# Bias-key logits with the 16 columns standing still, the last head's values one tile later, and a mask added by 128 rows

## The edit

It has three parts. The bias-key logits are made with the 16 columns as weights and the 1024 query columns streamed, ahead of the first chunk of projections. The result is 16 rows, ScalarE adds the constant as a bias per row while it copies them to SBUF, and eight transposes bring them to one query per partition where the products stood before. In the last head of the second attention the values of a batch, and its output product, come one tile later in the order of all three engines. The mask's matmul has 128 rows, of which 127 are zero; VectorE clears both of its operands at the start.

```diff
-    CROW = sb("constant_row", 3 * P, parts=1)
+    CROW = sb("constant_row", 3 * P + 32, parts=1)
-    MASK_ROWS_R = nc.alloc_sbuf_tensor_at("mask_rows", [1, P], F32R, offset=crow_at + 4 * P)[:, :]
+    MASK_ROWS_R = nc.alloc_sbuf_tensor_at("mask_rows", [P, P], F32R, offset=crow_at + 4 * (2 * P + 32))[:, :]
-    KROW = [sb(f"bias_key_const{a}", H3, parts=1)[:, :] for a in range(2)]
+    KCOL = [sb(f"bias_key_const{a}", 1, parts=H3)[:, :] for a in range(2)]
-    MASKB = nc.alloc_sbuf_tensor_at("mask_row", [1, B * TC], F32R, offset=x_at)[:, :]
+    MASKB = nc.alloc_sbuf_tensor_at("mask_row", [P, B * TC], F32R, offset=x_at)[:, :]
+    LT = ARENA[0:H3, c3.at:c3.at + N]
...
-                    mm(PS[0:32, 1, E:E + H3], ONES32[:, :], QK[a], start=True, stop=True).then_inc(a_gp, 1)
+                    mm(PS[0:H3, 1, E:E + 32], QK[a], ONES32[:, :], start=True, stop=True).then_inc(a_gp, 1)
...
# TensorE, cross
+                def last_turn(i, p):
+                    H = i * 2 + (p + a * H3)
+                    for n in range(NT):
+                        if n + 2 < NT:
+                            scores(n + 2, i, p)
+                        if n == 0:
+                            by_values(B - 1, i, 0, H - 1)
+                        elif n % 2 and n > 1:
+                            by_values((n - 3) // 2, i, p, H)
+                        transposes(n, H)
+                        if n == 1:
+                            out_product(B - 1, H - 1, 0)
+                        elif n % 2 == 0 and n > 2:
+                            out_product((n - 4) // 2, H, p)
+                    out_product(B - 2, H, p)
+                    by_values(B - 1, i, p, H)
+                    out_product(B - 1, H, p)
+
                 def turn(i, p, first=False, last=False):
                     H = i * 2 + (p + a * H3)
                     end = last and p
+                    if end and a:
+                        last_turn(i, p)
+                        return
...
+                for half in range(2):
+                    pe.wait_ge(n_out, 4 * (1 + a) + 2 * half + 2)
+                    for ct in range(CT):
+                        last = mm(PS[0:H3, 5 + half, :], GL[a][:, ct, :], HTF[:, ct, half * HALF:(half + 1) * HALF], start=ct == 0, stop=ct == CT - 1)
+                    last.then_inc(a_ltp, 1)
                 pe.wait_ge(a_w, a * H3 + 1)
                 pe.wait_ge(a_wv, a * (H3 // 2) + 1)
                 pe.wait_ge(a_hs, a + 1)
                 for c, (what, part) in enumerate(AHEAD):
                     chunk(a * NC3 + c, 0, what, part)
 
+                pe.wait_ge(a_lt, 2 * a + 2)
                 for i in range(NT):
-                    for ct in range(CT):
-                        mm(PS[:, 6, i * H3:(i + 1) * H3], HTF[:, ct, i * P:(i + 1) * P], GL[a][:, ct, :], start=ct == 0, stop=False)
-                    last = mm(PS[:, 6, i * H3:(i + 1) * H3], ONES_ROW, KROW[a], start=False, stop=True)
+                    last = pe.transpose(PS[:, 6, i * H3:(i + 1) * H3], LT[:, i * P:(i + 1) * P], IDENT[0:H3, 0:H3])
                 last.then_inc(a_lp, 1)
# VectorE, layer 0
-                dve.tensor_copy(MASK_ROWS_R, MASK_ROWS)
-                dve.tensor_scalar(MASKB, MASKI, 0.0, NEG, ALU.is_equal, ALU.mult).then_inc(p_mask, 1)
+                chain.link(dve.memset(MASK_ROWS_R.bitcast(F32), 0.0))
+                chain.link(dve.memset(MASKB.bitcast(F32), 0.0))
+                chain.wait()
+                dve.tensor_copy(MASK_ROWS_R[0:1], MASK_ROWS)
+                dve.tensor_scalar(MASKB[0:1], MASKI, 0.0, NEG, ALU.is_equal, ALU.mult).then_inc(p_mask, 1)
# VectorE, cross: last_turn
+                    for n in range(NT):
+                        if n + 2 < NT:
+                            row_max(n + 2, H, p)
+                        if n == 0:
+                            heads_low(B - 1, H - 1)
+                        elif n % 2 and n > 1:
+                            heads_low((n - 3) // 2, H)
+                        if n + 2 < NT:
+                            ins = reciprocal(n + 2, H, p)
+                            if n + 2 == NT - 1:
+                                ins.then_inc(a_h1, 1)
+                        probs_low(n, H)
+                        if n == 1:
+                            accumulate(B - 1, H - 1)
+                        elif n % 2 == 0 and n > 2:
+                            accumulate((n - 4) // 2, H)
+                    bias_probs(i, p, H)
+                    accumulate(B - 2, H)
+                    heads_low(B - 1, H)
+                    accumulate(B - 1, H)
# ScalarE
-                    A(KROW[r], PS[0:1, 1, E:E + H3], ACT.Copy).then_inc(a_g, 1)
+                    A(KCOL[r], PS[0:H3, 1, E:E + 1], ACT.Copy).then_inc(a_g, 1)
...
+                for half in range(2):
+                    act.wait_ge(a_ltp, 2 * a + half + 1)
+                    A(LT[:, half * HALF:(half + 1) * HALF], PS[0:H3, 5 + half, :], ACT.Identity, bias=KCOL[a]).then_inc(a_lt, 1)
...
# ScalarE, cross: last_turn
+                    for n in range(NT):
+                        if n + 2 < NT:
+                            exp(n + 2, H, p)
+                        if n == 0:
+                            heads_high(B - 1, H - 1)
+                        elif n % 2 and n > 1:
+                            heads_high((n - 3) // 2, H)
+                        probs_high(n, H)
+                    heads_high(B - 1, H)
```

More of the change, by code:

```diff
@@ L408, in build @@
     r_sel = sem("r_spread_sel")
-    a_dv, a_gp, a_g, a_bvp, a_bv, a_lp, a_lb = (sem(f"a_{x}") for x in ("dv", "g_ps", "g", "bv_ps", "bv", "l_ps", "lb"))
+    a_dv, a_gp, a_g, a_bvp, a_bv, a_ltp, a_lt, a_lp, a_lb = (
+        sem(f"a_{x}") for x in ("dv", "g_ps", "g", "bv_ps", "bv", "lt_ps", "lt", "l_ps", "lb"))
     a_cs, a_hs, a_pj, a_hi, a_lo = (sem(f"a_{x}") for x in ("ctx_split", "rows_split", "proj", "proj_high", "proj_low"))
@@ L477, in _ @@
         def _(sp):
-            for dst, src in ((CV[:, :], d["cvec"]), (CROW[:, :], d["crow"]), (MASKI, d["mask"])):
+            for dst, src in ((CV[:, :], d["cvec"]), (CROW[:, 0:3 * P], d["crow"]), (MASKI, d["mask"])):
                 sp.dma_start(dst, src).then_inc(ld_first, 16)
@@ L1443, in accumulate, with probs_low, bias_probs, last_turn @@
                     dve.tensor_tensor(rows, PS[:, 6, :].rearrange("p (k e) -> p k e", k=2), rows, ALU.add).then_inc(a_acc, 1)
+                def probs_low(n, H):
+                    dve.wait_ge(a_teh, H * NT + (n + 1))
+                    cols = slice(n % 2 * P, (n % 2 + 1) * P)
+                    dve.tensor_tensor(PT3[n // 2 % 2][1][:, :, cols], PS[:, T_BANKS[n % 2], :].rearrange("p (k n) -> p k n", k=KT3),
+                                      PT3[n // 2 % 2][0][:, :, cols].bitcast(F32), ALU.subtract).then_inc(a_tel, 1)
+                def bias_probs(i, p, H):
+                    dve.wait_ge(a_h1, H + 1)
+                    dve.tensor_copy(PBA[:, :, bass.ds(i * 2 + p, 1)].rearrange("p i h -> p (i h)"), PB[p]).then_inc(a_pb, 1)
+                def last_turn(i, p):
+                    H = i * 2 + (p + a * H3)
+                    for n in range(NT):
[18 more added lines that the diff above has]
+                    accumulate(B - 1, H)
                 def turn(i, p, first=False, last=False):
@@ L1480, in turn @@
                         if n == 7:
-                            dve.wait_ge(a_h1, H + 1)
-                            dve.tensor_copy(PBA[:, :, bass.ds(i * 2 + p, 1)].rearrange("p i h -> p (i h)"), PB[p]).then_inc(a_pb, 1)
+                            bias_probs(i, p, H)
                     if end:
@@ L1725, in heads_high, with probs_high, last_turn @@
                     A(CX3[b % 2][0], PS[:, 5, 0:T], ACT.Copy).then_inc(a_cth, 1)
+                def probs_high(n, H):
+                    act.wait_ge(a_t, H * NT + (n + 1))
+                    A(PT3[n // 2 % 2][0][:, :, (n % 2) * P:(n % 2 + 1) * P], PS[:, T_BANKS[n % 2], :].rearrange("p (k n) -> p k n", k=KT3),
+                      ACT.Copy).then_inc(a_teh, 1)
+                def last_turn(i, p):
+                    H = i * 2 + (p + a * H3)
+                    for n in range(NT):
[7 more added lines that the diff above has]
+                    heads_high(B - 1, H)
                 def turn(i, p, first=False, last=False):
@@ L1742, in turn @@
                                 heads_high(B - 1, H - 1)
-                        act.wait_ge(a_t, H * NT + (n + 1))
-                        A(PT3[n // 2 % 2][0][:, :, (n % 2) * P:(n % 2 + 1) * P], PS[:, T_BANKS[n % 2], :].rearrange("p (k n) -> p k n", k=KT3),
-                          ACT.Copy).then_inc(a_teh, 1)
+                        probs_high(n, H)
                         for c, (what, part) in todo[1:]:
```

## What the kernel has to compute

```python
# layer 0, 16 heads of 16 channels
attn = jnp.einsum('bkhd,bnhd->bhkn', q, kmat) / DH
full_mask = jnp.concatenate([attention_mask.astype(bool), jnp.ones((b, k_len), bool)], axis=-1)
attn = jnp.where(full_mask[:, None, None, :], attn, -jnp.inf)
attn = jax.nn.softmax(attn.astype(jnp.float32), axis=-1).astype(q.dtype)
...
# layer 3, called twice; 16 heads of 128 channels, 1024 queries in all
def _cross_attention(q_in, kv_in, wq, bq, wk, bk, wv, bv, wo, bo, bias_k, bias_v):
    qh = (q_in @ wq + bq).reshape(b, q_len, H, K)
    kh = (kv_in @ wk + bk).reshape(b, t, H, K)
    vh = (kv_in @ wv + bv).reshape(b, t, H, K)
    kh = jnp.concatenate([kh, jnp.broadcast_to(bias_k, (b, 1, H, K))], axis=1)
    vh = jnp.concatenate([vh, jnp.broadcast_to(bias_v, (b, 1, H, K))], axis=1)
    logits = jnp.einsum('bqhk,bthk->bhqt', qh, kh) / scale
    weights = jax.nn.softmax(logits, axis=-1)
    ctx = jnp.einsum('bhqt,bthk->bqhk', weights, vh).reshape(b, q_len, H * K)
    return ctx @ wo + bo
```

## Baseline

| | |
|---|---|
| median of 3 runs | 2037.18 us (2032.7 to 2040.3) |
| the profiled execution | 2034.81 us, span 2032.8 us |
| TensorE matmul busy | 1836.6 us, 90% |
| VectorE busy | 1398.5 us, 69% |
| ScalarE busy | 947.3 us, 47% |
| mean granted TensorE clock | 0.956 |
| granted clock, 853 to 864 us, 864 to 866 us | 0.63, 0.50 |
| granted clock, 1426 to 1432 us, 1432 to 1434 us | 0.50, 0.81 |
| 18 to 280 us: TensorE, VectorE, ScalarE busy | 238.39, 174.90, 128.42 us |
| 1926 to 1936 us: TensorE, VectorE, ScalarE busy | 5.22, 6.33, 4.61 us |

### Its profile

One profiled execution on the slowest core, in us unless ns is written; L12 is line 12 of the kernel. 1 busy time (PEld: TensorE's weight loads), 2 busy tenths in 40 slices (PEclk: granted clock), 3 DMA queues, 4 the chain that ended last, 5 costly groups with the idle time before them and its releaser, 6 DMA issues.

```text
span 2032.8 us, 30885 instructions
## 1 busy us (share of the span) xinstructions
PE 1836.6 (90%) x10128; PEld 1387.4 (68%) x10128; DVE 1398.5 (69%) x3122; ACT 947.3 (47%) x2039; POOL 530.8 (26%) x960
## 2 busy tenths in 40 slices
PE   7898998889887976699999999987999999999979
PEld 4555555633434334589888898875898889888846
DVE  6665772258777793478888787875687888878740
ACT  2544563222323323355555565553455555555531
POOL 3000001002311230143434334322333343434210
PEclk9988999989998997699999999997999999999979
DMA  3000002110200020100000000000000000000010
GB/s 137 14 3 17 1 4 101 54 49 0 83 0 1 0 84 0 32 9 22 21 13 21 8 21 13 10 14 19 9 22 14 21 12 16 21 13 11 1 42 21
DMA packets 18505, 48.40 MB, mean 24 GB/s; under 512 B 2292, under 2 KB 8823, under 8 KB 16631
## 3 DMA queue, kind: packets, MB, share of 16 engines
q1 hardware_dynamic: 18424, 47.34, 7.0%
HBM read 46.22 MB, written 1.05 MB: 23 GB/s over the span
## 4 chain that ended last, share of the span: by engine, by line
PE 51%; DVE 6%; issue 3%; ACT 3%; DVEq 0%; ACTq 0%
PE psum L980 40%; PE psum L1017 5%; PE psum L606 1%; PE psum L614 1%; ACT arena L1720 1%; DVE a_probs_low L1469 1%; DVE small L1418 1%; PE psum L937 1%; PE psum L1081 1%; DVE x_by_token L1443 0%; DVE arena L1152 0%; PE psum L1104 0%; PE psum L593 0%; PE psum L1082 0%; DVE small L1430 0%
## 5 line engine op out<-in xcount | busy, mean ns | idle before, releaser
L1814 POOL TENSOR_TENSOR arena<-arena,small 128x32 f32<-128x32 f32 x256 | 61.3, 239 | 705.3 <-DVE small L1430 705.3
L1720 ACT ACTIVATE arena<-psum,small 128x512 f32<-128x512 f32 x256 | 175.7, 686 | 133.9 <-DVE small L1424 131.4
L980 PE MATMUL psum<-a_probs_high,a_values_high 128*128 128x256 f32 x512 | 146.9, 287 | 36.5 <-issue 21.7
L1469 DVE TENSOR_TENSOR a_probs_low<-psum,a_probs_high 128x512 fp32r<-128x512 f32 x256 | 176.3, 689 | 1.6 <-ACT a_probs_high L1744 1.6
L1418 DVE TENSOR_REDUCE small<-psum 128x1 f32<-128x512 f32 x256 | 174.5, 682 | 3.7 <-PE psum L980 3.7
L1815 POOL TENSOR_SCALAR arena<-arena,small 128x480 f32<-128x480 f32 x256 | 171.0, 668 | 0.0
L1711 ACT ACTIVATE a_keys_high<-psum,arena 128x512 fp32r<-128x512 f32 x128 | 88.1, 688 | 162.5 <-PE psum L980 162.5
L1017 PE MATMUL psum<-selections,arena 128*128 128x128 f32 x1024 | 154.7, 274 | 0.0
L1905 POOL TENSOR_TENSOR arena<-arena 128x512 f32<-128x512 f32 x64 | 80.1, 1253 | 285.7 <-DVE arena L1260 218.5
L1744 ACT ACTIVATE a_probs_high<-psum 128x512 fp32r<-128x512 f32 x256 | 151.7, 593 | 3.0 <-PE psum L1017 1.5
L980 PE MATMUL psum<-a_value_weights_high,ctx_high 128*128 128x256 f32 x512 | 145.3, 284 | 0.4 <-DVE a_queries_low L1399 0.3
(11 more groups left out here) (258 smaller groups left out, 4994.8 us busy)
## 6 DMA issues: line engine op xcount, KB each, us to landing
arena<-in_wp SPq DMA_DIRECT2D x32, 257.0 KB, 2.7
arena<-in_w SPq DMA_DIRECT2D x4, 1024.0 KB, 6.1
ctx_by_channel<-in_wqt SPq DMA_DIRECT2D x2, 2048.0 KB, 11.3
ctx_by_channel<-in_wof SPq DMA_DIRECT2D x2, 2048.0 KB, 8.0
arena<-in_wo SPq DMA_DIRECT2D x32, 128.0 KB, 2.0
arena<-in_wv SPq DMA_DIRECT2D x16, 256.0 KB, 2.8
rwkv_weights<-in_rw SPq DMA_DIRECT2D x1, 3040.0 KB, 9.9
arena<-in_rw SPq DMA_DIRECT2D x1, 3040.0 KB, 9.9
```

Source lines behind the costliest of these rows:

```text
L980: ins = mm(out, x[u], y[v], start=k == 0 and j == 0, stop=k == len(lhsTs) - 1 and j == len(PARTS) - 1)
L1469: dve.tensor_tensor(PT3[n // 2 % 2][1][:, :, cols], PS[:, T_BANKS[n % 2], :].rearrange("p (k n) -> p k n", k=KT3), PT3[n // 2 % 2][0][:, : ...
L1720: A(P3[:, n % 4, :], PS[:, n % 2, :], ACT.Exp, bias=small(1, n, p), scale=SCALE3, accum_out=small(2, n, p)).then_inc(a_exp, 1)
```

## A guess before measuring

TensorE, running in program order, was taken to bound the kernel at all three places; 14.5 us (logits, net) + 7 (mask) + 3.5 (last head) = 25 us saved, giving 2012 us, range 2004 to 2021.

## On the chip

Run time went down by 1.3%.

| | before | changed |
|---|---|---|
| median | 2036.86 us (2032.7 to 2040.3, 4 runs) | 2010.9 us (2007.84 to 2011.4, 4 runs) |
| ratio, 95% interval | | 0.987 [0.9849, 0.9891] |
| span of the profiled execution | 2032.8 us | 2008.7 us |
| matmul busy, instructions | 1836.6 us, 10128 | 1813.0 us, 10064 |
| mean granted TensorE clock | 0.956 | 0.961 |

The kernel became 26.0 us faster; 2012 us was forecast, in a range of 2004 to 2021.

The account below looks back on a forecast made before the run.

Parts of the forecast that it names:

- The bias-key logits: Block ahead of both attentions' first scores: 17.8 us, replaced by eight transposes of 1.2 us each, saves 15.4 us; net part 14.5.
- The products in the idle time: Four float32 products moved ahead of each attention's first chunk, partly held by TensorE's idle time: charged 1.5 to 2 us each.
- The clock behind the block: First scores of both attentions: without the block no fall to half clock, another 1.2 us per attention, 2.4 us saved.
- The mask: 32 one-row mask matmuls: 9 to 11 us of TensorE time go, counted as 7 us, TensorE being busy 238 of 262.
- The last head: 2.46 us gap before each batch's values: one tile later, VectorE limits; about 1.2 us of each returns, 3.5 us.

## Afterwards

### Why the prediction was right, and where its steps missed

**The main cause.** The bias-key logits gave 16.0 us of the 26.0 us: with them alone the kernel took 2020.4 us against 2036.37 us, ratio 0.9919 [0.9902, 0.9935]. The old block stood in front of the first scores, with TensorE bound to its program order. It loaded 128 columns of weights to stream 16, broke its run of 128-row matmuls with 1-row matmuls, and fell to the half clock on the way; to the first scores it took 10.04 and 8.54 us. Of the new form only eight small transposes of 0.67 us in all and the waits for the copy stand there, 1.69 and 1.68 us. The forecast said 15.4 us for this step by an estimate of 1.2 us for the transposes; the profiled executions show 15.2 us with the waits. The two are near by offset: the transposes were cheaper than the estimate, a wait of 1.0 us for the copy came in with them that it left out, and the old block's own wait of 0.4 us, which it did not count either, went.

**The products in the idle time.** The forecast charged 1.5 to 2 us for each attention. In the first the products ran from 827.45 to 833.6 us, partly at half clock, and the chunks of projections started 3.6 us later behind the normalization than before. TensorE came to the chunks at full clock, and these took 2.3 us less, so the products cost 1.4 us net. In the second they took 3.61 us at full clock inside the wait, the chunks were not delayed, and they took 1.3 us less, so the charge was a gain. With the products put behind the chunks the kernel took 2018.56 us, 7.7 us above the changed one, so about half of the gain from the logits hangs on the place. Of that, 1.9 us in each attention goes with the clock: with the products behind the chunks it fell to 0.5 in the first scores, and the stretch behind them took 489.0 us and not 487.1. The Trainium skill, "TensorE: Matmul & The Clock Gate", section "LDWEIGHTS (loading the stationary operand)", has the load's time go by the columns and not by the rows. The trace leans that way, though an eighth of the columns took half the time: a load of 16 columns of 128 rows took 100 ns in the median, one of 128 columns 192 ns, and one of 128 columns with a single row 184 ns.

**The clock behind the block.** The forecast added 2.4 us, 1.2 us in each attention, because the first scores would run at full clock. They did (0.23 us from start to start, 0.43 us before). TensorE then waited 1.25 us for ScalarE's exponential before the next scores, where it had waited 0.66 us, so 0.7 us was left there. From the first scores to the last product of the projections each attention took 487.2 and 487.1 us rather than 488.9, 1.7 and 1.8 us less; with the new logits alone it was 0.5 us less. In the second attention this gain stayed. In the first it went again: from there to the next normalization the changed kernel took 48.4 us at a mean granted clock of 0.79, the kernel before 45.1 us at 0.91. So the step had the first scores right and failed in that the term would reach the end: over the two attentions almost nothing is left of it, and the better placing of the products made up for it. The first attention from its first scores to the next normalization took 535.6 to 536.5 us in the four profiled kernels with the new logits, and 534.0 to 536.6 us in the four with the old block.

What brings the clock down in front of the scores stays open. It is not the 1-row matmuls: with the constant added by 128 rows it still fell from 1.0 to 0.5 inside the block, and the kernel took 2034.02 us, 3.4 us less than 2037.4. Nor does it take the old block's 16 streamed columns: with the new products put behind the chunks, where they stream 512 columns, it fell too, in the first scores of both attentions, while with the same eight transposes and the products ahead of the chunks it stayed at 1.0.

**The mask.** The forecast was 7 us, and alone it gave 7.0 us (2029.39 us, ratio 0.9963 [0.9951, 0.9976]). The step behind it was partly wrong. It took 9 to 11 us of TensorE's time for gone and counted 7 us of it, since TensorE was busy for 238 of 262 us there. The matmuls themselves gave by estimate 9.3 us: 32 of them, and one near 18 us cost 0.09 us less ahead of its start and 0.20 us less behind it. Layer 0 passed on about all of it: the first MLP's products started 11.5 us earlier with the mask alone and 9.1 us earlier in the changed kernel. A part of both, and what goes beyond 9.3 us, may be the clock's, as the granted clock from 100 to 200 us was 0.97 in both and 0.90 before; no run separates the two. What was lost came later, by the clock: in the changed kernel the MLP's first products took 30.14 us, not 27.70, as the granted clock was 0.61 from 330 to 340 us, where they start; before, it had been 0.97 from 340 to 350 us, where they started. With the mask alone 1.1 us of the loss fell in the first attention and 2.6 us ahead of the second one's first scores. The cost is that of a changed row count: with 32 rows in the changed kernel the matmul took 502 ns again, against 516 with 1 row and 395 with 128, and the kernel 2016.57 us, 5.7 us more. Few rows among few rows cost nothing: sixteen matmuls of 17 rows in a row took 0.23 us for 256 columns each, and products of 128 rows 0.45 us for 512. The Trainium skill, "TensorEngine Tiling (Array Packing)", section "Key Properties", says that changing the tiling mode drains TensorE. If 1 row and 32 rows are both another mode than 128 rows, then by that rule 32 rows between 128 cost about what 1 row does, and the trace agrees in its times; no run shows a drain itself.

**The last head.** This step missed. It said that about 1.2 us of each gap of 2.46 us return, 3.5 us in all. With the later values alone the kernel took 2035.62 us, ratio 0.9996 [0.9987, 1.0006], so the end moved by less than that run can tell. The gap ahead of the values did shrink to 0.4 us, but 1.8 to 2.0 us of wait appeared ahead of the output products. Two tiles still take 7.3 us, since a tile takes 3.64 us on the path from VectorE's row maximum over ScalarE's exponential back to VectorE's low part and the next row maximum, and that path is as it was. This is read from the timelines; no run changed the loop itself. The forecast named VectorE as the limit behind the gap, and gave it too short a period. What the profile shows is 1.4 us less from the last product of the projections to the transposes of the bias probabilities, from the edges of that stretch and one shorter tile. It took 33.1 us in all four profiled kernels with the new order and 33.7 to 35.2 us with the old one, so only 0.6 us of it is beyond the spread. In the run with this part alone 1.3 us went again behind it, where the clock fell earlier.

**The sum.** Alone, the three parts gave 16.0, 7.0 and 0.75 us, 23.7 us, and together 26.0 us, which the interval of each allows. Forecast were 14.5, 7 and 3.5. That the total of 25 us came so near is in part luck: a missing 2.8 us in the last head and a clock term that did not reach the end stood against a placing of the products that cost about 0.1 us for both attentions and not 3 to 4 us. The mask's 7.0 us is in part luck too, as it is what 9.3 us or more at layer 0 left after falls of the clock that the forecast did not name.

### What to carry to other kernels

Where a few columns are streamed past many weights, make the few columns the weights and look for an engine's wait that can hold the products; here each of the two was worth about half. Keep the row count of neighbouring matmuls equal, with zero rows if need be, as a break in it cost 0.1 to 0.2 us on either side. Before moving an operation out of a gap, measure the period of the loop on the other engines: when it equals the period that the gap is part of, expect the gap only to move, as it did here.

### What was not expected of the hardware

- The row count matters by being different, not by being small: 1 row 516 ns, 32 rows 502 ns, 128 rows 395 ns for the same 512 columns between matmuls of 128 rows; 17 rows among 17 rows ran as fast per column as 128 among 128.
- TensorE was busy without a break in the block of 16-column matmuls, and its clock was taken from 1.0 to 0.5 all the same, while in the kernel before it stayed at 1.0 over stretches with idle gaps of 2.5 us, as in the last head up to 1944 us. With the later values alone it fell inside the last head, to 0.52 from 1936 to 1938 us.
- The clock's falls move between stretches when work ahead of them shifts: the same 64 products of the first MLP took 27.70 or 30.14 us, and the same old block of the second attention's logits 8.54 or 10.04 us. Terms of one or two microseconds can't be added up from one profiled execution.
